# Two graph-attention layers: steps in pairs, 28 gathers in a row, scans and hand-over without TensorE

## The chip, the cores and the metric

One Trainium2 chip, one core of it. The metric is device time in microseconds of one execution; lower is better. Engines: PE (TensorE), DVE (VectorE), ACT (ScalarE), POOL (GpSimd), SP (SyncE, which here only issues DMAs). Each has its own instruction stream, and they meet only through semaphores.

## The reference, cut to what matters

12500 nodes with 256 features, 200000 edges sorted by destination. Layer norm and ReLU, then two graph-attention layers (4 heads of 64), GELU after each, and the input added at the end.

```
def gat(h_in, W, a_s, a_d, b, src, dst, n):      # src, dst: edges and one self loop per node
    h = (h_in @ W).reshape(n, 4, 64)
    e = leaky_relu(sum(h * a_s, -1)[src] + sum(h * a_d, -1)[dst], 0.2)
    ex = exp(e - segment_max(e, dst)[dst])
    alpha = ex / segment_sum(ex, dst)[dst]
    return segment_sum(h[src] * alpha[:, :, None], dst).reshape(n, 256) + b
```

## The kernel before, in words

A prologue computes, for all nodes, a row of 264 values (4 heads of 64 features, one logit as source and one as destination each) into a table in memory, and lays out the edge lists. Then each layer runs 112 steps. A step takes one chunk of 1792 edges (128 partitions x 14 slots) against one window of 128 destination nodes.

For each step POOL issues 14 indirect gathers (L510), each fetching the source rows of one slot, 128 rows. Before them it waits for `sum_done` of four steps earlier, which frees the buffer, and for the step's edge list. SP loads in one serial order, per step: the edge list, the destinations (`dst_b`, 448 KB), the scan marks, in layer 1 the input rows, and the window's own rows (`self_row`).

The maximum per destination, which the softmax needs, is found by scans: DVE scans along the 14 slots of each partition (L894, L896); TensorE transposes the run ends into rows; DVE scans these over the 128 partitions (L919, L921); TensorE transposes the carries back. `falls` then gives logit minus maximum, ACT takes the exponential, DVE (10 slots, L880) and ACT (4 slots, L581) scale the gathered rows, and TensorE sums them per destination: 14 products of a one-hot matrix with the gathered rows (L1158; fp32, so each is two instructions). The logits of destinations reach the edges by a second one-hot, four bf16 products (L1129, which signal `ad_done`).

A window's nodes can have edges in the chunk before. So what a step has summed for the last node goes to the next step: `total` times a one-hot `heir` on TensorE (L1168).

The engines run a software pipeline over five roles, one step apart: known, landed, weighed, finished, stored. Each engine's body lists its work in a fixed order, four steps per loop iteration (`NB` = 4 buffers), with four iterations of filling and draining per layer. `t.done(k)` is the semaphore count of k steps ago.

Of the kernel before, what the change touches and what calls it, by code (L numbers as in the profile page):

```python
# [13 lines left out]
P = 128  # L14
# [9 lines left out]
def two_layer_graph_attention(nc, x, src, dst, edge_attr, W0, a_src0, a_dst0, b0, W1, a_src1, a_dst1, b1, out):  # L24
# [4 lines left out]

    N, D = x.shape  # L30
# [12 lines left out]
    NB = 4  # L43
# [5 lines left out]
    PARTS = [(0, 4), (4, 7), (7, 10), (10, SLOTS)]  # L49
    DVE_PARTS = 3  # L50
# [9 lines left out]
    with ExitStack() as ctx:  # L60
# [17 lines left out]
        bank = [ctx.enter_context(nc.psum_tensor(f"bank{i}", [P, 512], F32)) for i in range(8)]  # L78

        carries = bank[1][:, 2 * P:2 * P + 2 * H]  # L80
        edge_w = bank[2][:, 0:SLOTS * H]
        numbers = bank[2][:, P:2 * P]

        rows_all = sb("rows_all", [P, NB, SLOTS, ROW])
        G = [rows_all[:, u] for u in range(NB)]
# [46 lines left out]
        T_CHUNK, T_BASE, T_CLAMP = range(3)  # L132
        steps_i = sb("steps_i", [P, 3, 2 * STEPS], I32)
        quads_f = sb("quads_f", [P, 1])
        quads_i = sb("quads_i", [P, 1], I32)
        rounds = sb("rounds", [P, 1], I32)
# [11 lines left out]
        edge = [sb(f"edge{u}", [P, 5, SLOTS]) for u in range(NB)]  # L148
        mark = [sb(f"mark{u}", [H, 4, P]) for u in range(NB)]
        dst_b = [sb(f"dst_b{k}", [P, CH], I16) for k in range(2)]  # L150
        self_row = [sb(f"self_row{u}", [P, ROW]) for u in range(NB)]
        x_row = [sb(f"x_row{u}", [P, D]) for u in range(NB)]
        dloc = sb("dloc", [P, SLOTS])
        node = sb("node", [P, 1])
        onehot = [sb(f"onehot{k}", [P, SLOTS, P]) for k in range(2)]
# [4 lines left out]
        logit_p = sb("logit_p", [P, QUADS * (P + SQ)], BF16)  # L160
        part = [logit_p[:].rearrange("p (q w) -> p q w", q=QUADS)[:, :, j * 2 * H:(j + 1) * 2 * H].rearrange("p q (k h) -> p q k h", h=H) for j in range(3)]
        node_logit = sb("node_logit", [P, SLOTS * SQ])
        logit_r = sb("logit_r", [P, 2, H])
        PITCH = SLOTS + 1
        turn = sb("turn", [P, H * PITCH + 1])
        value = sb("value", [P, 2, H, PITCH])
        ahead = sb("ahead", [P, H, PITCH])
        behind = sb("behind", [P, H, PITCH])
        run_max = sb("run_max", [P, H, PITCH])
        RP = P + 3  # L170
        runs = sb("runs", [H, 2 * RP])
        carry = sb("carry", [H, 2, P])
        of_node = sb("of_node", [P, 2, H, SLOTS])
        known = sb("known", [P, H, SLOTS])
        reach = sb("reach", [P, 2, H, SLOTS])
        reached = sb("reached", [P, H, SLOTS])
        pre = sb("pre", [P, 2, H, SLOTS])
        logit = sb("logit", [P, 2, H, SLOTS])
# [1056 lines left out]
```

## Time and profile before

| what | value |
|---|---|
| median of the runs (lowest to highest) | 5337.95 us (5337.48 to 5339.63) |
| profiled execution, whole / span in the trace | 5324.98 us / 5323.2 us |
| granted TensorE clock, mean | 0.732 of full speed |
| busy: PE / DVE / ACT / POOL | 54% / 66% / 42% / 58% |
| gathers on POOL | 3136 |

Times are microseconds from the start of the span; an engine's busy time counts only its instructions, not its waits. A releaser is what ended an idle time. "issue" means that the profile shows nothing that was waited for, "remote" that the releaser isn't among the recorded work. Ends of matmuls are modelled. In timelines equal instructions in a row are one line (xN).

### The profile page before, as it was taken

How to read it: one execution, taken by the hardware profiler on the slowest of the kernel's cores; microseconds unless marked ns; L12 is line 12 of the kernel's file. 1: busy time of each engine (PE TensorE's matmuls, PEld its weight loads, DVE VectorE, ACT ScalarE, POOL GpSimd, SP SyncE). 2: the span in 40 equal slices, each digit the busy share in tenths (PEclk: the TensorE clock that was granted, in tenths of full speed). 3: DMA queues.
4: the chain of work that ended last, by engine and by line, in shares of the span. 5: the costliest groups of instructions: out<-in, count | busy, mean ns of one | idle time of the engine just before them, and what ended most of it. 6: DMA issues, size and time to landing. Idle time of an engine off the chain costs nothing. (4 is left out here: it accounts for less than half of the span.)

```text
span 5323.2 us, 63382 instructions
## 1 busy us (share of the span) xinstructions
PE 2875.4 (54%) x9790; PEld 1949.7 (37%) x9790; DVE 3530.1 (66%) x12390; ACT 2248.2 (42%) x7167; POOL 3063.8 (58%) x3189
## 2 busy tenths in 40 slices
PE   6366656666666666666534445445445445444454
PEld 5244434444444444444323333333333233233333
DVE  5477677767777676777556666666666666666666
ACT  4244444444444444444424434434434434334434
POOL 3466666666666666666365555555555555555553
PEclk9777777777777777777767777777777777777777
DMA  6444444444444444444244444444444444444442
GB/s 213 126 124 124 123 127 126 123 124 126 125 123 122 123 124 123 125 125 123 82 117 125 124 123 127 126 122 126 125 123 126 124 124 125 123 126 124 124 127 79
DMA packets 342190, 661.78 MB, mean 124 GB/s; under 512 B 99106, under 2 KB 211530, under 8 KB 341914
## 3 DMA queue, kind: packets, MB, share of 16 engines
q0 software_dynamic: 151056, 429.17, 30.6%
q1 hardware_dynamic: 128952, 172.16, 11.1%
q10 hardware_dynamic: 62018, 59.05, 3.2%
q14 instruction: 156, 1.28, 0.1%
q8 instruction: 8, 0.13, 0.0%
HBM read 597.44 MB, written 62.65 MB: 124 GB/s over the span
## 5 line engine op out<-in xcount | busy, mean ns | idle before, releaser
L510 POOL DMA_INDIRECT rows_all<-table,edge x3136 | 3022.7, 964 | 2181.5 <-issue 1135.2
L1158 PE MATMUL bank<-rows_all,onehot 128*128 128x264 f32 x6272 | 1976.8, 477 | 155.5 <-remote 107.1
L1158 PEld LDWEIGHTS bank<-rows_all,onehot 128*128 128x128 f32 x6272 | 1463.2, 240 | 632.6 <-issue 223.5
L581 ACT ACTIVATE rows_all<-rows_all 128x64 f32<-128x64 f32 x3584 | 882.3, 337 | 18.6 <-issue 14.4
L1139 PE MATMUL bank<-ident,ahead 128*4 128x128 f32 x224 | 82.2, 367 | 1354.5 <-DVE behind L896 1103.8
L937 DVE TENSOR_SCALAR weight<-bank 128x4 f32<-128x4 f32 x224 | 36.1, 161 | 1085.3 <-remote 999.5
L880 DVE TENSOR_TENSOR rows_all<-rows_all,bank 128x768 f32<-128x768 f32 (+1 forms) x672 | 658.2, 1034 | 0.0
L594 ACT ACTIVATE share<-node_d 128x8 f32<-128x8 f32 x224 | 46.7, 209 | 1329.3 <-DVE node_d L966 1319.8
L905 DVE TENSOR_TENSOR onehot<-bank,dloc 128x1792 f32<-128x1792 f32 x224 | 453.5, 2024 | 173.1 <-remote 120.7
L1139 PEld LDWEIGHTS bank<-ident,ahead 128*4 128x4 f32 x224 | 18.4, 82 | 1439.4 <-DVE ahead L894 970.7
L628 ACT ACTIVATE row<-bank 128x264 f32<-128x264 f32 x112 | 43.7, 390 | 1155.6 <-remote 1138.6
L1168 PE MATMUL bank<-total,heir 128*128 128x264 f32 x448 | 272.4, 711 | 387.9 <-DVE total L1005 188.2
L620 ACT ACT_TABLE_LOAD x224 | 287.4, 1283 | 181.6 <-ACT row L628 72.8
L1176 PE MATMUL bank<-ident,act_o 128*128 128x128 f32 x224 | 68.4, 402 | 437.9 <-ACT act_o L620 349.7
L1168 PEld LDWEIGHTS bank<-total,heir 128*128 128x128 f32 x448 | 112.1, 311 | 489.9 <-DVE total L1005 300.4
L594 ACT ACT_TABLE_LOAD x222 | 284.8, 1283 | 3.9
L1129 PE MATMUL bank<-onehotT,logit_p 128*128 128x448 bf16 x896 | 220.8, 372 | 36.0 <-issue 21.1
L603 ACT ACTIVATE own_part<-self_row,share 128x64 f32<-128x64 f32 x896 | 239.1, 357 | 0.0
L599 ACT ACTIVATE old_part<-bank,share 128x65 f32<-128x65 f32 x896 | 208.2, 316 | 11.8
L1176 PEld LDWEIGHTS bank<-ident,act_o 128*128 128x128 f32 x224 | 30.3, 186 | 487.4 <-ACT act_o L620 245.2
L1019 DVE SCALAR_TENSOR_TENSOR mean_o<-summed,inv,bias 128x64 f32<-128x64 f32 x896 | 196.1, 279 | 8.0
L620 ACT ACTIVATE act_o<-mean_o 128x256 f32<-128x256 f32 x224 | 93.3, 416 | 195.7 <-DVE mean_o L1019 107.4
(167 smaller groups left out, 3780.8 us busy)
## 6 DMA issues: line engine op xcount, KB each, us to landing
dst_b<-dst_row SPq DMA_DIRECT2D x224, 448.0 KB
rows_all<-table,edge POOLq DMA_INDIRECT x3136
self_row<-table SPq DMA_DIRECT2D x224, 132.0 KB
table<-row ACTq DMA_DIRECT2D x113, 132.0 KB
x_row<-in_x_dram SPq DMA_DIRECT2D x112, 128.0 KB
out_dram<-y_out ACTq DMA_DIRECT2D x112, 128.0 KB
act_pad<-act_o ACTq DMA_DIRECT2D x112, 128.0 KB
table<-row ACTq DMA_DIRECT2D x24, 528.0 KB, 3.8
```

What stands on the lines that cost most here:

```text
L510: nc.gpsimd.indirect_dma_start(out=G[u][:, j, :], out_offset=None, in_=table[L][0:N, :], in_offset=bass.IndirectOffsetOnAxis(ap=index[:, j ...
L581: last = nc.scalar.activation(G4[t.u][:, j, h, 0:C], G4[t.u][:, j, h, 0:C], ACT.Copy, scale=G4[t.u][:, j, h, C:C + 1])
L594: nc.scalar.activation(share[:], node_d[:], ACT.Exp).then_inc(s["share_ready"], 1)
L599: last = nc.scalar.activation(old_part[:, h, :], bank[5][:, h * HW:h * HW + C + 1], ACT.Copy, scale=share[:, 1, h:h + 1])
L603: last = nc.scalar.activation(own_part[:, h, :], self_row[t.u][:, h * HW:h * HW + C], ACT.Copy, scale=share[:, 0, h:h + 1])
L620: nc.scalar.activation(act_o[t.half][:], mean_o[:], ACT.Gelu).then_inc(s["act_ready"], 1)
L880: nc.vector.tensor_tensor(rows[:, :, 0:C], rows[:, :, 0:C], wide(edge_w[:, t0 * H:t1 * H], 2, C), ALU.mult).then_inc(s["weighted"][nth], 1)
L905: nc.vector.tensor_tensor(onehot[t.half][:], wide(numbers, 1, SLOTS), wide(dloc[:], 2, P), ALU.is_equal).then_inc(s["onehot_ready"], 1)
L1019: last = nc.vector.scalar_tensor_tensor(out=mean_o[:, h * C:(h + 1) * C], in0=summed[:, h, :], scalar=inv[:, h:h + 1], in1=bias[:, t.L, h ...
L1129: last = nc.tensor.matmul(bank[0][:, 0:SLOTS * SQ], logit_p[:, q * P:(q + 1) * P], of[:, q], start=(q == 0), stop=(q == QUADS - 1))
L1158: last = nc.tensor.matmul(bank[3 + t.half][:, 0:ROW], onehot[t.half][:, j, :], G[t.u][:, j, :], start=(j == 0), stop=(j == SLOTS - 1))
L1168: nc.tensor.matmul(bank[5][:, 0:ROW], heir[:], total[:].rearrange("p h c -> p (h c)"), start=True, stop=True).then_inc(s["old_done"], 1)
```

## The change

The unit of the pipeline becomes a pair of two steps. There are two pairs in the four buffers, and the roles are known, landed, finished, multiplied, stored, one pair apart.

- POOL issues the 28 gathers of a pair in a row. Before them it waits for `sum_done` of two pairs ago and for `ad_done` of the pair before, in layer 0 also for transposes and rows of earlier pairs.
- The run ends reach rows, and the carries come back, by 32x32-block transposes on DVE with small copies and additions on four partitions; TensorE's transposes for them go.
- The hand-over goes through memory: `total` is stored, and one row of it is loaded into `old_row`, twice per pair. The `heir` product on TensorE goes.
- TensorE per iteration: next rows, all sums of the landed pair, transposes of outputs, logits of the known pair, so that its results are used one iteration later.
- DVE, ACT: most operations cover both steps; the one-hots of edges have one buffer per pair; DVE scales 20 of 28 slots, ACT 8. Normalizing becomes two 512-wide operations.
- SP's loads join the pipeline, in the order shown.

```diff
-    PARTS = [(0, 4), (4, 7), (7, 10), (10, SLOTS)]
-    DVE_PARTS = 3
+    PS = 2 * SLOTS
+    PAIRS = NB // 2
+    PARTS = [(0, 4), (4, 9), (9, SLOTS), (SLOTS, 20), (20, PS)]
+    DVE_PARTS = 4
+    PRE = 4
...
+            def hand_over(t, k):
+
+                sp.wait_ge(s["total_ready"], t.step(k, 0))
+                nc.sync.sem_inc(hands_begun, 1)
+                sp.dma_start(hand[k][0:P, :], total[:, k].rearrange("p h c -> p (h c)")).then_inc(s["hand_stored"][k], 16)
+                heir = sp.value_load(steps_i[0:1, T_HEIR, bass.ds(t.first + k, 1)], min_val=0, max_val=P)
+                sp.wait_ge(s["hand_stored"][k], t.k * 16 + 16)
+                nc.sync.sem_inc(hands_begun, 1)
+                sp.dma_start(old_row[0:1, 1 - k], hand[k][bass.ds(heir, 1), :]).then_inc(s["old_landed"][1 - k], 16)
...
+            def sp_body(stored_, multiplied, finished, landed, known_):
+                if known_:
+                    load_edges(known_)
+                    load_nodes(known_)
+                if finished:
+                    load_inputs(finished)
+                    hand_over(finished, 0)
+                if known_:
+                    load_own(known_, 0)
+                    load_own(known_, 1)
+                if finished:
+                    hand_over(finished, 1)
...
-                        pool.wait_ge(s["sum_done"], t.done(4))
-                        pool.wait_ge(s["edge_landed"][u], t.landed(16))
+                        pool.wait_ge(s["ad_done"], t.done(1))
+                        if L == 0:
+                            pool.wait_ge(s["actT_done"], t.done(3))
+                            pool.wait_ge(s["row_done"], t.done(4))
+                        pool.wait_ge(s["sum_done"], t.done(2))
+                        pool.wait_ge(s["edge_landed"][v], t.landed(32))
...
+            def ends_to_rows(t):
+                dve.wait_ge(s["ahead_ready"], t.done(0))
+                dve.wait_ge(s["behind_ready"], t.done(0))
+                dve.wait_ge(s["ends_t_ready"], t.done(1))
+                nc.vector.tensor_copy(ends[:, 0:2, 0:H], ahead[:, :, SLOTS - 1].rearrange("p (s h) -> p s h", h=H))
+                nc.vector.tensor_copy(ends[:, 2:4, 0:H], behind[:, :, 0].rearrange("p (s h) -> p s h", h=H)).then_inc(s["ends_ready"], 1)
...
+                nc.vector.transpose(ends_t[:].rearrange("p b w -> p (b w)"), ends[:].rearrange("p b w -> p (b w)")).then_inc(s["ends_t_ready"], 1)
...
+                for q in range(QUADS):
+                    last = nc.vector.tensor_copy(rows_h[:, :, q * SQ:(q + 1) * SQ], ends_t[q * SQ:q * SQ + H, :, :])
+                last.then_inc(s["rows_h_ready"], 1)
...
+            def carries_back(t):
...
+                for q in range(QUADS):
+                    last = nc.vector.tensor_tensor(carry[q * SQ:q * SQ + H].rearrange("h (a s) i -> h a s i", s=2), run[:, q], m[:, q], ALU.add)
+                last.then_inc(s["carry_ready"], 1)
+                dve.wait_ge(s["carry_ready"], t.done(0))
+                dve.wait_ge(s["reach_ready"], t.step(1, 1))
+                nc.vector.transpose(carry_t[:].rearrange("p b w -> p (b w)"), carry[:].rearrange("p b w -> p (b w)")).then_inc(s["carry_t_ready"], 1)
...
+            def node_shares(t, k):
+                own = logits_of(t)[:, k]
+                old = old_row[:, k].rearrange("p (h c) -> p h c", h=H)
+
+                dve.wait_ge(s["old_landed"][k], t.k * 16 + 16)
...
+            def dve_body(stored_, multiplied, finished, landed, known_):
+                if multiplied:
+                    residual(multiplied)
+                if finished:
+                    maxima_of_nodes(finished)
+                    node_shares(finished, 0)
+                if landed:
+                    logits_of_edges(landed)
+                if finished:
+                    node_totals(finished, 0)
+                if landed:
+                    scan_runs(landed)
+                    ends_to_rows(landed)
+                    scan_partitions(landed)
+                if finished:
+                    node_shares(finished, 1)
+                if landed:
+                    carries_back(landed)
+                    falls(landed)
+                if finished:
+                    node_totals(finished, 1)
+                if landed:
+                    one_hots_of_edges(landed)
+                    for nth in range(DVE_PARTS):
+                        weigh(landed, nth)
+                if finished:
+                    node_means(finished)
+                if known_:
+                    if not landed:
+                        load_bias(known_)
+                    one_hots_of_nodes(known_)
+                    logit_parts(known_)
...
+            def pe_body(stored_, multiplied, finished, landed, known_):
+                if multiplied:
+                    next_rows(multiplied)
+                if landed:
+                    for n in range(len(PARTS)):
+                        sum_up(landed, n)
+                if finished:
+                    transpose_act(finished)
+                if known_:
+                    logits_to_edges(known_)
```

ACT's body becomes: outputs and rows of earlier pairs, `shares` of step 0, stores, `shares` of step 1, then one exponential and 32 scalings (`weigh_last`) for the landed pair, and one GELU of 512 columns for the finished pair. A DVE operation waits for its predecessor's semaphore where it reads its result, as before.

## Rows read from the trace of the kernel before

**Rows 1.** The page, its first part: busy time by engine.
```profile
PE 2875.4 (54%) x9790; PEld 1949.7 (37%) x9790; DVE 3530.1 (66%) x12390; ACT 2248.2 (42%) x7167; POOL 3063.8 (58%) x3189
```

**Rows 2.** Waits: engine, line, what ended it; us in total, times, longest.
```profile
DVE weight L937 <- remote: 999.5, 179, 10.0
...
DVE value L886 <- DMA rows_all<-table,edge: 41.1, 4, 17.2
```

**Rows 3.** Timeline of POOL, layer 0: start, us, operation, idle time before it.
```profile
1501.21 0.94 POOL L510 DMA_INDIRECT rows_all<-table,edge  x1 [5.31 <-PE bank L1158]
...
1518.81 0.95 POOL L510 DMA_INDIRECT rows_all<-table,edge  x1 [0.30 <-issue]
1523.12 0.94 POOL L510 DMA_INDIRECT rows_all<-table,edge  x1 [3.37 <-remote]
```

**Rows 4.** Timeline of PE, the same step and the start of layer 1.
```profile
1515.15 2.05 PE L1158 MATMUL bank<-rows_all,onehot 128*128 128x264 f32 x8
1517.03 0.92 PE L1129 MATMUL bank<-onehotT,logit_p 128*128 128x448 bf16 x4
...
2697.88 2.05 PE L1158 MATMUL bank<-rows_all,onehot 128*128 128x264 f32 x8
2708.15 1.65 PE L1129 MATMUL bank<-onehotT,logit_p 128*128 128x448 bf16 x4 [8.22 <-issue]
```

**Rows 5.** Timeline of DVE in four windows.
```profile
209.39 0.22 DVE L992 TENSOR_TENSOR value<-reached,known 128x56 f32<-128x56 f32 x1 [1.18 <-issue]
...
213.59 0.22 DVE L1000 TENSOR_TENSOR fall<-logit 128x56 f32<-128x56 f32 x1 [1.13 <-DVE logit L996]
...
1513.74 0.18 DVE L869 CAST logit_p<-logit_r 128x32 bf16<-128x32 f32 x1
1513.96 0.19 DVE L871 TENSOR_TENSOR logit_p<-logit_r,logit_p 128x32 bf16<-128x32 f32 x1
...
1522.32 0.16 DVE L937 TENSOR_SCALAR weight<-bank 128x4 f32<-128x4 f32 x1 [5.90 <-remote]
...
2722.25 0.16 DVE L937 TENSOR_SCALAR weight<-bank 128x4 f32<-128x4 f32 x1 [9.98 <-remote]
```

**Rows 6.** Timeline of POOL at the starts and the end of the layers.
```profile
180.46 1.04 POOL L510 DMA_INDIRECT rows_all<-table,edge  x1 [126.66 <-issue]
...
260.09 0.94 POOL L510 DMA_INDIRECT rows_all<-table,edge  x1 [8.78 <-remote]
...
2643.54 0.94 POOL L510 DMA_INDIRECT rows_all<-table,edge  x1 [68.41 <-issue]
...
2723.12 0.94 POOL L510 DMA_INDIRECT rows_all<-table,edge  x1 [9.57 <-remote]
...
5257.11 0.94 POOL L510 DMA_INDIRECT rows_all<-table,edge  x1 [0.30 <-issue]
```

**Rows 7.** Timeline of POOL in a step of layer 1.
```profile
3532.20 1.36 POOL L510 DMA_INDIRECT rows_all<-table,edge  x1 [0.30 <-issue]
...
3546.33 0.99 POOL L510 DMA_INDIRECT rows_all<-table,edge  x1 [5.27 <-DMA edge<-edges]
```

**Rows 8.** Windows, layer 0: us; busy of PE, PEld, DVE, ACT, POOL; clock, DMA.
```profile
1000.00:1900.00 900.00, 551.43 (x1837) 370.44 (x1836) 631.96 (x2208) 414.79 (x1341) 562.51 (x585) 0.74 0.45 124
```

**Rows 9.** Groups by line and shape: busy us, mean ns | idle before, releasers.
```profile
L510 POOL DMA_INDIRECT rows_all<-table,edge x3136 | 3022.7, 964 | 2181.5 <-issue 1135.2 <-DMA edge<-edges 711.8 <-remote 199.9
...
L972 DVE STREAM_TRANSPOSE node_logit<-bank 128x448 f32<-128x448 f32 x224 | 143.8, 642 | 0.0
...
L853 DVE COPY runs<-runs 4x1 f32<-4x1 f32 x224 | 31.2, 139 | 1.2 <-DVE carry L926 1.2
```

**Rows 10.** The chain that ended last, near its end: start, us, what.
```profile
5315.98 1.68 DMA act_pad<-act_o
```

**Rows 11.** Timeline of SP's queue at the start of layer 1.
```profile
2712.24 0.70 SPq L368 DMA_DIRECT2D edge<-edges  x1
```

**Rows 12.** Timeline of ACT in the step of rows 3.
```profile
1505.11 3.91 ACT L581 ACTIVATE rows_all<-rows_all 128x64 f32<-128x64 f32 x16
```

More of the change, by code:

```diff
@@ L159, in two_layer_graph_attention @@
         QUADS = P // SQ
[L160 to L163, printed above, removed]
+        logit_p = sb("logit_p", [P, 2, QUADS * (P + SQ)], BF16)
+        part = [logit_p[:].rearrange("p s (q w) -> p s q w", q=QUADS)[:, :, :, j * 2 * H:(j + 1) * 2 * H] for j in range(3)]
@@ L303, in pipeline @@
+                with eng.Fori(0, last) as r:
                     counts = {}
-                    for j in range(NB):
+                    for j in range(PAIRS):
                         run(r, j, counts)
                 counts = {}
-                for j in range(NB):
-                    run(rounds_, j, counts, n=NB - j)
-        CONSTS, ALL_CONSTS = 9, 17
+                for j in range(ALONG):
+                    run(last, j, counts, n=ALONG - j)
+        CONSTS, ALL_CONSTS = 9, 19
         WHOLE, LAST = [P] * GROUP, [P, REST - P]
@@ L434, in _ @@
             pool.dma_start(table[0][N:NPAD, :], zero[:]).then_inc(zero_stored, 16)
+            for k in range(2):
+                pool.dma_start(hand[k][P:P + 1, :], zero[0:1, :]).then_inc(zero_stored, 16)
             link(nc.gpsimd.memset(turn[:], -BIG))
@@ L650, in act_body @@
-                if weighed:
-                    weigh_last(weighed)
-                if stored_:
-                    store(stored_)
+                    store_rows(stored_, 1)
+                if multiplied:
+                    store_outputs(multiplied, 0)
+                if finished:
+                    shares(finished, 1)
+                if multiplied:
+                    store_outputs(multiplied, 1)
+                if landed:
+                    exponentials(landed)
+                    weigh_last(landed)
@@ new lines, in one_hots_of_nodes @@
+                for k in range(2):
+                    dve.wait_ge(s["onehotT_ready"], t.step(k, 1))
+                    nc.vector.tensor_scalar(node[:, k:k + 1], node_f[:], steps[:, F_BASE, bass.ds(t.first + k, 1)], None, ALU.add
+                                            ).then_inc(s["node_ready"], 1)
+                dve.wait_ge(s["edge_landed"][t.h], t.landed(32))
+                dve.wait_ge(s["run_ready"], t.done(1))
+                nc.vector.tensor_copy(turn[:, 0:2 * H * PITCH].rearrange("p (s h t) -> p s h t", h=H, t=PITCH)[:, :, :, 1:SLOTS],
+                                      wide(edge[t.h][:, :, E_TURN, 1:SLOTS], 2, H)).then_inc(s["turn_ready"], 1)
@@ L860, in logit_parts @@
+                for k in range(2):
+                    dve.wait_ge(s["dst_landed"][k], t.k * 16 + 16)
+                    dve.wait_ge(s["node_ready"], t.step(k, 0))
+                    dve.wait_ge(s["ad_done"], t.done(1))
+                    nc.vector.tensor_scalar(onehotT[k][:].rearrange("d t e -> d (t e)"), dst_b[k][:], node[:, k:k + 1], None, ALU.is_equal
+                                            ).then_inc(s["onehotT_ready"], 1)
             def logit_parts(t):
-                of = logits_of(t.u)
@@ L982, in falls @@
[L982 to L988 removed]
+                dve.wait_ge(s["carry_t_ready"], t.done(1))
```

732 lines of the change are left out of this document (377 added, 355 removed).

## Prediction

> **What bounds the kernel now.** I read the busy shares first, then the waits, then the timelines of single steps. No engine is full: DVE, the busiest, works 66% of the span [rows 1]. So the bound is a cycle of waits, and the list of waits names it [rows 2]: DVE's L937, the first reader of a step's edge sums, waits 999.5 us for "remote", a releaser that the profile can't place, while gathered rows are waited for only 4 times, 41.1 us in all (L886).
>
> The timelines show what "remote" is. In one step of layer 0 POOL issues its 14 gathers from 1501.21 to 1519.76 and starts the next run at 1523.12 [rows 3]. TensorE's last matmuls of the edge sums (L1158, 8 of 28) end at 1517.20 and its logits (L1129) at 1517.95 [rows 4], yet DVE's L937, which waits for nothing but those sums, starts at 1522.32 [rows 5]. The result was finished and not seen for 5.1 us; DVE saw it 2.6 us after the last gather ended, and POOL restarted 0.8 us later. The start of layer 1 shows the same at full size. POOL there issues 56 gathers without a wait, 2643.54 to 2713.55, one per 1.25 us, and its next begins at 2723.12 after 9.57 us idle [rows 6]. The last sums end at 2699.93 [rows 4], and DVE sees them at 2722.25 [rows 5], 22 us later and 8.7 us after the last gather. So while POOL gathers, late TensorE results are held back, and the hold outlasts the run the more the longer the run was: counted from the first gather the release came after 21.1 us for 14 gathers and after 78.7 us for 56. That is 1.37 us per further gather.
>
> The period is therefore gathers, plus drain, plus restart. Between the 56 gathers that open a layer and its last gather lie 108 steps: 260.09 to 2575.13 in layer 0 (the next layer's first gather had waited 68.41 us) and 2723.12 to 5258.06 in layer 1 [rows 6]. Less one last run of 17.5 us (14 x 1.25), over 107 intervals, that is 21.47 and 23.53 us per step, so 42.9 and 47.1 us for two. Layer 1 pays more since its edge list is loaded only after the release: 5.27 us of POOL's idle time end with that load [rows 7].
>
> **The change, part by part.**
>
> *Runs of 28.* By the two measured runs the release comes 21.1 + 14 x 1.37 = 40.3 us after the first gather; with 0.8 us of restart the shortest pair is 41.1 us. From below: if the drain stayed at 2.6 us, 28 x 1.25 + 2.6 + 0.8 = 38.4 us.
>
> *What must be ready at the release.* POOL now also waits for `ad_done` of the pair before, TensorE's last product of an iteration, and all 28 gathers are queued behind that wait. It needs that pair's `logit_parts` from DVE and stands in TensorE's queue behind all five parts of the sums, so DVE's whole iteration must fit into the run.
>
> DVE's busy time was 631.96 us in 900 us of layer 0 [rows 8], 15.1 us per step, 30.1 us for two. Added are two block transposes of 128x128 (unmeasured; between a 4x1 copy, 0.14 us, and the 128x448 one from PSUM, 0.64 us [rows 9]; I take 0.25 each as it has a quarter of the columns), eight small copies and additions on four partitions and two copies of run ends (0.2 each, near the smallest row), 2.5 us together. Removed are the heir one-hot and the fixed part of merged instructions: 12390 instructions over 224 steps [rows 1] are 110 for two steps, the new order has about 80, and at 0.1 us each (less than the smallest row) 30 fewer are 3 us. The two about cancel; one-hots and weighing keep their size. So 30 us of work and perhaps 3 us of waits for ACT stand against 41.1: it fits if DVE runs undisturbed.
>
> It doesn't. DVE's own results are paced too: from 209.39 to 213.59 four dependent operations of 0.22 to 0.28 us follow each other every 1.40 us [rows 5]. That was 29 us into a run of 56; 12.5 us into a short run (1513.74 and 1513.96) they still followed at 0.22 us. After the change DVE has some 72 results a pair. Its first 40 or so (node shares, logits, scans, falls) should come early and prompt; the other 25 to 30 follow at up to 1.40 us each, 35 to 42 us, if nothing frees them. The release does. I therefore expect only the end of DVE's order, `logit_parts`, to be outside: 1.0 us (five operations at about 0.2), and behind it TensorE's 8 logit matmuls, 2 x 0.92 = 1.9 us (or 2 x 1.65 = 3.3) [rows 4]. That makes a pair 41.1 + 1.0 + 1.9 = 44.0 us. If everything is inside, it is 41.1; the other end is with the rivals.
>
> *Hand-over through memory.* The carried row leaves TensorE (two matmuls) and becomes a store, a wait, and a load of one row. The nearest row is 1.68 us for a 128 KB store [rows 10], so about 3.5 us for the two, from the first `node_totals` to the second `node_shares`, behind which carries, falls, one-hots and weighing are queued on DVE. Cover: scans and end rows of the landed pair, about 4.5 us of DVE. SP is the risk: late in a long run one of its instructions takes 0.70 us [rows 11], and each issue is five or more. Then the row comes 3 us late, and what is late next is `falls`, pushed into the paced stretch. On SP the next pair's edge loads stand behind both hand-overs.
>
> *ACT.* One pair of table loads instead of two is covered work before and after; I cost it at nothing, since ACT is busy 42% [rows 1]. ACT now scales 8 of 28 slots in one string of 32 activations, 7.8 us by [rows 12], after the exponentials.
>
> *Copies.* One gather in layer 1 took 1.36 us instead of 0.95 [rows 7]; DVE built its one-hot of destinations (L857) at that time. All 3136 gathers average 0.964 us [rows 9], so today's several copies a step lengthen few, and I leave 1.25 us per gather. 
>
> **The sum.** 180.46 (first gather) + 2 x (41.1 + 34.7) + 68.4 + 65.1 = 465.6 us, and 108 cycles: 465.6 + 108 x 44.0 = 5218 us against a span of 5323.2. Break-even is a cycle of 45.0 us. The profiled run took 5324.98 us, 13 us under the median of 5337.95 us of the runs shown; adding the 14.8 us from span to median gives 5230 us.
>
> **Rivals** (times as medians).
> 1. *All inside the run*: cycle 41.1, 4920 us. For it: DVE's 30 us. Against: the pacing. Chance 0.25.
> 2. *ACT's scales are held like TensorE's results*, so that the last part of the sums (8 matmuls, 2.05 us), four transposes (half of that, 1.0) and the logits (1.9 to 3.3) run after the release: 46.0 to 47.4, 5450 to 5600 us, slower. For it: in layer 0 ACT's 16 activations end at 1509.02 [rows 12], and TensorE's last part, which needs them, starts only at 1515.15 [rows 4]. It decides when ACT's 32 are seen later than about 35 us into the run. Chance 0.19.
> 3. *Pacing reaches the falls*: the hand-over comes late, nine more results are paced before the one-hots, and about 8 us of weighing follow the release: cycle 52, 6100 us (5700 to 6500). Chance 0.15.
> 4. *Copies lengthen gathers*: ten at 0.41 us on the shortest cycle, 45.2, about 5360 us. Chance 0.04.
> 5. *The drain does not grow*: cycle 38.4, about 4620 us. The 56-gather run speaks against it. Chance 0.04.
>
> **How the numbers follow.** My forecast has 0.33; with cycles of 43.0 to 44.9 its own range is 5120 to 5330 us. 0.2% either way, 10 us, is about what a measurement here can tell. Faster: rivals 1 and 5 and 0.28 of the forecast, 0.57; same: 0.04 at the forecast's upper end; slower: the rest, 0.39. The range runs from just under rival 1, 4880, to the beginning of rival 3, 5760, which leaves out rival 5 and most of rival 3.
>
> **What would show it.** POOL runs of 28 gathers some 35 us long, then about 5 us of drain; DVE's first instruction of `maxima_of_nodes` near the release; pairs 43 to 45 us apart in both layers, so that layer 1 gains and layer 0 does not. It is wrong if weighing or one-hots run later than 5 us after the last gather (rival 3), if TensorE's last eight sums start only at the release (rival 2), or if POOL's idle time still ends with the edge load.

## The result: slower by 6.5%

The changed kernel takes 5684.95 us (median of 8 runs, 5676.28 to 5691.33) against 5336.85 us for the kernel before, run alternately with it: ratio 1.0652, 95% interval 1.0640 to 1.0664. The profiled execution took 5678.83 us, its span 5676.9 us, 353.7 us more than the span before.

No engine became fuller. The first part of the page after, beside [rows 1]: DVE, TensorE, ACT and POOL are all busy for less time than before, in a longer span, and DVE has a quarter fewer instructions.

```profile
PE 2305.5 (41%) x8446; PEld 1763.6 (31%) x8446; DVE 3371.6 (59%) x9431; ACT 2100.2 (37%) x6495; POOL 3058.5 (54%) x3195
```

So it is again a cycle of waits. The list of waits after (engine, tile, line, what ended it: us in total, times, longest), the counterpart of [rows 2]:

```profile
ACT rows_all L671 <- issue: 1368.3, 1363, 1.8
...
POOL rows_all L600 <- PE psum L1297: 1019.9, 81, 15.2
PE psum L1311 <- remote: 1009.6, 70, 58.5
...
DVE weight L1119 <- PE psum L1311: 650.9, 112, 17.9
...
POOL rows_all L600 <- DMA edge<-edges: 128.1, 1, 128.1
...
DVE no_old L1136 <- DMA old_row<-hand: 26.4, 18, 3.8
```

POOL now waits 1019.9 us for TensorE's logits (L1297), which stand behind all the sums of a pair. DVE's first reader of the edge sums (L1119) goes on as soon as TensorE has them, where before the releaser could not be placed; the "remote" has moved one engine upstream, to TensorE's sums (L1311). ACT's scales (L671) lose 1368.3 us in 1363 pieces of about 1 us that no wait explains. Two things did vanish: the edge list is waited for once, at the start, and the row that is handed over through memory (L1136) is waited for 26.4 us in the whole run; another 46.7 us of idle time at that line have no releaser in the profile, so it is at most 0.7 us a pair.

One pair of layer 0 shows the chain. POOL's timeline (start, us, operation, idle time before it), and the first and last starts of pairs in both layers, as in [rows 3] and [rows 6]:

```profile
268.58 0.94 POOL L600 DMA_INDIRECT rows_all<-table,edge  x1 [16.67 <-issue]
...
1525.77 0.94 POOL L600 DMA_INDIRECT rows_all<-table,edge  x1 [12.40 <-issue]
...
1561.43 0.95 POOL L600 DMA_INDIRECT rows_all<-table,edge  x1 [0.30 <-issue]
1575.33 0.95 POOL L600 DMA_INDIRECT rows_all<-table,edge  x1 [12.95 <-PE psum L1297]
...
2836.16 0.94 POOL L600 DMA_INDIRECT rows_all<-table,edge  x1 [12.58 <-PE psum L1297]
...
3032.98 0.94 POOL L600 DMA_INDIRECT rows_all<-table,edge  x1 [15.25 <-PE psum L1297]
...
5569.79 0.94 POOL L600 DMA_INDIRECT rows_all<-table,edge  x1 [13.08 <-PE psum L1297]
```

The run of 28 lasts 36.6 us, and then POOL stands for 12.95 us. Between the first and the last pair shown of each layer lie 53 pairs: (2836.16 - 268.58) / 53 = 48.4 us in layer 0 and (5569.79 - 3032.98) / 53 = 47.9 us in layer 1, against 42.9 and 47.1 before. Layer 0 pays nearly all of it.

What ACT did in that pair:

```profile
1538.56 5.69 ACT L671 ACTIVATE rows_all<-rows_all 128x64 f32<-128x64 f32 x23
1545.31 0.35 ACT L671 ACTIVATE rows_all<-rows_all 128x64 f32<-128x64 f32 x1 [1.05 <-issue]
...
1556.54 0.35 ACT L671 ACTIVATE rows_all<-rows_all 128x64 f32<-128x64 f32 x1 [1.04 <-issue]
```

Twenty-three of the 32 scales follow each other every 0.25 us; the last nine come one at a time, mostly 1.40 us apart, though nothing is waited for. The last ends at 1556.89. TensorE, whose last part of the sums needs exactly that:

```profile
1543.97 11.11 PE L1311 MATMUL psum<-rows_all,onehot 128*128 128x264 f32 x40 [17.54 <-issue]
1565.68 6.86 PE L1311 MATMUL psum<-rows_all,onehot 128*128 128x264 f32 x16 [10.60 <-remote]
1572.38 0.60 PE L1321 MATMUL psum<-ident,xg 128*128 128x128 f32 x4
1572.82 1.68 PE L1297 MATMUL psum<-onehotT,logit_p 128*128 128x448 bf16 x8
```

It goes on at 1565.68, 8.8 us after ACT's last scale ended, 3.3 us after the last gather ended, and 39.9 us after the first gather. That is the release. Over the 102 pairs in the middles of the layers (51 in each) it came 39.97 us after the first gather and 4.4 us after the last one's end, on average. How early ACT was differs: its last scale ended 35.2 us after the first gather in layer 0 and 39.5 us in layer 1 (means), there in 38 of 51 pairs less than 1 us before the sums went on. So in most pairs of layer 1 ACT itself was not done until the gathers had drained.

In the pair shown DVE had ended its own order ten microseconds before the release. That is not the rule: in 71 of the 102 pairs its last logit part (L984) ended after the release, as in the next pair, where the sums go on at 1614.82. In all 102 it ended before the sums did. DVE in both pairs, then TensorE in the second:

```profile
1555.18 0.27 DVE L984 TENSOR_TENSOR logit_p<-logit_r,logit_p 128x64 bf16<-128x64 f32 x1 [0.27 <-DVE logit_p L982]
1572.58 0.17 DVE L1119 TENSOR_SCALAR weight<-psum 128x8 f32<-128x8 f32 x1 [17.13 <-PE psum L1311]
...
1614.93 0.23 DVE L984 TENSOR_TENSOR logit_p<-logit_r,logit_p 128x64 bf16<-128x64 f32 x1
```
```profile
1614.82 6.19 PE L1311 MATMUL psum<-rows_all,onehot 128*128 128x264 f32 x16 [8.82 <-ACT rows_all L671]
```

So the pair shown first is 39.9 us to the release, 6.7 of sums, 0.4 until the logits, 1.7 of logits, 0.8 of restart: 49.5 of the 49.56 us from 1525.77 to 1575.33. The average pair is 48.2.

Why 16 instructions take 6.86 us, 0.43 each, when 40 took 11.11, 0.28 each, is in the windows (us; busy time of PE, PEld, DVE, ACT, POOL; granted TensorE clock; share of DMA; GB/s):

```profile
1543.90:1555.00 11.10, 11.03 (x40) 8.90 (x40) 8.99 (x17) 2.79 (x9) 8.55 (x9) 0.82 0.41 110
1565.60:1572.40 6.80, 6.72 (x17) 5.18 (x18) 0.00 (x0) 1.91 (x2) 0.00 (x0) 0.54 0.19 54
```

After 10.60 us without a matmul the granted clock is 0.54, close to the lower of its two levels, 1.2 GHz; in the first stretch it was 0.82.

### The profile page after: what moved, and what is told of

Read it like the earlier page. It is cut to its first block and busy times, and to the rows that moved or that the text cites. A ratio compares the mean times of both kernels' runs of the same rounds, so it can differ in the third digit from the quotient of the medians.

```text
span 5676.9 us, 58844 instructions
## 1 busy us (share of the span) xinstructions
PE 2305.5 (41%) x8446; PEld 1763.6 (31%) x8446; DVE 3371.6 (59%) x9431; ACT 2100.2 (37%) x6495; POOL 3058.5 (54%) x3195
## 5 line engine op out<-in xcount | busy, mean ns | idle before, releaser
L1311 PE MATMUL psum<-rows_all,onehot 128*128 128x264 f32 x6272 | 1878.4, 470 | 3251.3 <-issue 1172.0
L1311 PEld LDWEIGHTS psum<-rows_all,onehot 128*128 128x128 f32 x6272 | 1469.7, 238 | 3662.2 <-issue 2591.0
L671 ACT ACTIVATE rows_all<-rows_all 128x64 f32<-128x64 f32 x3584 | 1019.2, 339 | 1376.5 <-issue 1368.3
L1113 DVE TENSOR_TENSOR rows_all<-rows_all,psum 128x1024 f32<-128x1024 f32 x448 | 634.9, 1478 | 0.0
L1107 DVE TENSOR_TENSOR onehot<-psum,dloc 128x1792 f32<-128x1792 f32 x224 | 442.3, 2013 | 53.0 <-remote 38.6
L689 ACT ACTIVATE share<-node_d 128x8 f32<-128x8 f32 x224 | 46.7, 208 | 986.9 <-DVE node_d L1155 570.9
L1119 DVE TENSOR_SCALAR weight<-psum 128x8 f32<-128x8 f32 x112 | 18.6, 166 | 650.9 <-PE psum L1311 650.9
L966 DVE TENSOR_SCALAR onehotT<-dst_b,node 128x1792 bf16<-128x1792 int16 x224 | 151.7, 693 | 187.9 <-remote 118.7
L693 ACT ACTIVATE hn<-old_row,share 128x65 f32<-128x65 f32 x896 | 239.0, 338 | 15.9
L697 ACT ACTIVATE hn<-self_row,share 128x64 f32<-128x64 f32 x896 | 234.8, 333 | 0.0
L1297 PE MATMUL psum<-onehotT,logit_p 128*128 128x448 bf16 x896 | 190.8, 356 | 29.0 <-issue 16.1
L995 DVE TENSOR_REDUCE of_node<-w_a 128x112 f32<-128x336 f32 x224 | 150.8, 712 | 0.0
```

The lines of the kernel that those rows point to most:

```text
L671: last = nc.scalar.activation(G4[t.h][:, j, h, 0:C], G4[t.h][:, j, h, 0:C], ACT.Copy, scale=G4[t.h][:, j, h, C:C + 1])
L689: nc.scalar.activation(share[:, k], node_d[:, k], ACT.Exp).then_inc(s["share_ready"], 1)
L693: last = nc.scalar.activation(old_part[:, k, h, :], old_row[:, k, h * HW:h * HW + C + 1], ACT.Copy, scale=share[:, k, 1, h:h + 1])
L697: last = nc.scalar.activation(own_part[:, k * H + h, :], self_row[t.h][:, k, h * HW:h * HW + C], ACT.Copy, scale=share[:, k, 0, h:h + 1])
L966: nc.vector.tensor_scalar(onehotT[k][:].rearrange("d t e -> d (t e)"), dst_b[k][:], node[:, k:k + 1], None, ALU.is_equal).then_inc(s["oneh ...
L995: nc.vector.tensor_reduce(of_node[:, k].rearrange("p a h t -> p (a h) t"), node_logit[k][:].rearrange("p (t c) -> p t c", c=SQ)[:, :, 0:6 ...
```

## The experiments

The theory, formed from these rows: during a run of gathers each engine gets some number of instructions through promptly, then one per 1.4 us or so, and what is late in an engine's order is seen only at the release. Twenty-eight in a row make the run long enough for ACT's string of 32 to fall into that. The rival: the other parts of the change (DVE's transposes, the memory hand-over, results a pair ahead) cost the time, and the run's length does not matter. On the chip of `e5_split`, `e6_dve_all_split` and `e7_half_sums` the kernel before took 5455.5 us, on the others 5324 to 5333, so ratios are compared within one chip.

**`e1_dve_all`: all 28 slots scaled on DVE, none on ACT.**

```
-    DVE_PARTS = 4
+    DVE_PARTS = 5
...
-                    weigh_last(landed)
...
-                pe.wait_ge(s["act_weighted"] if part == DVE_PARTS else s["weighted"][part], t.done(0))
+                pe.wait_ge(s["weighted"][part], t.done(0))
```

> The changed kernel, with DVE scaling all 28 slots and ACT none. Theory (ACT's last scales are held until the gathers have drained, and 16 sum matmuls, transposes and logits then run in the open): everything is ready at the release, so a pair takes 39.9 us to the release and 0.8 us of restart, 40.7 to 41.5 us instead of about 48.3; 108 cycles plus 466 us give 4860 to 4950 us, ratio to the kernel before 0.91 to 0.93. DVE's 8 more slots cost it 2.4 us, inside its idle 17 us. Rival 1 (long runs hold back TensorE's work itself, whoever scales): no change against the changed kernel, 5650 to 5700 us. Rival 2 (DVE is close to its limit in the paced stretch): slower than the changed kernel, over 5700 us.

5530.83 us, ratio 1.0379 (1.0353 to 1.0405). ACT's string is worth 2.7 points of the 6.5, and the expectation of a gain fell, as did the ranges of both rivals: the theory had a second victim that it did not name. TensorE's timeline:

```profile
1500.37 12.01 PE L1301 MATMUL psum<-rows_all,onehot 128*128 128x264 f32 x45 [17.26 <-DVE rows_all L1103]
1513.99 0.38 PE L1301 MATMUL psum<-rows_all,onehot 128*128 128x264 f32 x1 [1.62 <-issue]
1516.80 0.38 PE L1301 MATMUL psum<-rows_all,onehot 128*128 128x264 f32 x1 [2.42 <-issue]
...
1522.39 4.15 PE L1301 MATMUL psum<-rows_all,onehot 128*128 128x264 f32 x8 [2.21 <-issue]
```

With its input now early, TensorE itself does 45 of 56 instructions without a gap, three more 2.8 us apart, and the other eight back to back after the release. Of 102 middle pairs the string breaks in 81, each time after 44 to 46 sums, at 30 to 40 us into the run. Pairs average 46.8 us in layer 0 and 46.5 in layer 1.

**`e2_act4`: four slots on ACT (16 scales, as before), 24 on DVE.**

```
-    PARTS = [(0, 4), (4, 9), (9, SLOTS), (SLOTS, 20), (20, PS)]
+    PARTS = [(0, 4), (4, 9), (9, SLOTS), (SLOTS, 24), (24, PS)]
```

> The changed kernel, with ACT scaling 4 of 28 slots (16 activations) and DVE 24. If ACT is slowed only after some number of instructions in a run (in the changed kernel the 24th of its 32 activations is the first that comes late), all 16 are issued and seen in time: a pair of about 41 us, 4860 to 4990 us. If ACT's completion is held whenever it comes late in the run, 8 sum matmuls at 0.44 us, transposes 0.4, logits 1.7 and the restart 0.8 follow the release at 39.9: 46.3 us in layer 0, about 5400 to 5480 us. If ACT doesn't matter: 5650 to 5700 us.

5531.76 us, ratio 1.0382 (1.0357 to 1.0407), on the chip of `e1_dve_all` and equal to it. None of the three expected ranges was met: ACT's 16 scales take 3.93 us without a gap, as the first one supposed, but TensorE again stops after 44 or 45 sums. Once ACT's string is short enough, making it shorter gives nothing.

**`e3_before_dve_all`: the kernel before with all 14 slots of a step on DVE.** The same edit, on the kernel before.

> The kernel before, with DVE scaling all 14 slots of a step and ACT none. Theory: before the change TensorE's late part still ended inside the run (1517.2 of a release at 1522.3), so taking ACT out moves nothing that waits: ratio 0.99 to 1.01. Rival (ACT's late scales already cost time before): faster by 2 to 5%.

5298.94 us, ratio 0.9939 (0.9916 to 0.9961), as the theory expected. In runs of 14 ACT's string costs 0.6%, in runs of 28 2.7 points. Most of what `e1_dve_all` gave back belongs to the long run.

**`e4_half_gathers`: `e1_dve_all` with 7 of 14 slots gathered.** It leaves out the other half of the gathers; those slots keep what they held. All else is done on 28 slots.

```
-                            for j in range(SLOTS):
+                            for j in range(SLOTS // 2):
...
-                dve.wait_ge(s["landed"][2 * t.h], t.landed(16 * SLOTS))
+                dve.wait_ge(s["landed"][2 * t.h], t.landed(8 * SLOTS))
```

> Like the first kernel (DVE scales all), but only 7 of 14 slots of each step are gathered, the other slots hold zeros at the start and whatever the passes leave in them; all other work is kept. Theory (with ACT out, the period is the gathers' run and its drain): the release comes about 20.7 us after the first gather, and DVE's iteration of about 35 us becomes the bound: 4250 to 4400 us. Rival (the period is DVE's or TensorE's chain already): 4850 to 4950 us, no change against the first.

4645.28 us in a single run, where the kernel before takes 5332.48. TensorE does all 56 unbroken, in all 102 middle pairs, and its next sums wait only for DVE's weighing:

```profile
1536.38 15.69 PE L1303 MATMUL psum<-rows_all,onehot 128*128 128x264 f32 x56 [17.56 <-DVE rows_all L1105]
...
1552.34 1.68 PE L1289 MATMUL psum<-onehotT,logit_p 128*128 128x448 bf16 x8
```

The size was wrong: I expected DVE's 35 us to set the pair, and it is 37.4 in layer 0 and 40.5 in layer 1. Chain by chain, in the pair shown: about 19 us from the logits through DVE's first weighed part, 15.7 of sums and 2.0 to the end of the logits. So the changed order has a floor of its own: 37 us in layer 0, under the 40.7 of release and restart, but 40.5 in layer 1, level with them.

**`e5_split`: the changed kernel, one pause.** POOL waits, ahead of the pair's 15th gather, until the first 14 have landed. This undoes the run of 28 and nothing else.

```
+                            if k == 1:
+                                pool.wait_ge(s["landed"][2 * v], t.landed(16 * SLOTS))
```

> The changed kernel as it is (ACT scales 8 slots), but POOL waits before a pair's second 14 gathers until its first 14 have landed. Theory (what costs is the length of the run: each engine gets some 50 instructions through promptly per run, and after that about one per 1.4 us until the gathers have drained): the pause of about 2 us in the middle drains the first half, ACT's 32 scalings and TensorE's sums get through, and a pair costs two runs of 19 to 21 us plus what is left at the end: 42 to 44 us, 5000 to 5230 us. Rival (the late work depends on the time since the pair's first gather or on its place in the order, not on the length of a run): the second run holds as the first did, the pause is added: 50 us, 5750 to 5900 us.

5329.79 us, ratio 0.9766 (0.9745 to 0.9787): an added wait turns 6.5% slower into 2.3% faster, on the chip on which the kernel before is slow; this kernel was not run on another. POOL in one pair:

```profile
1528.95 0.94 POOL L603 DMA_INDIRECT rows_all<-table,edge  x1 [8.98 <-issue]
...
1549.21 0.94 POOL L603 DMA_INDIRECT rows_all<-table,edge  x1 [2.59 <-DMA rows_all<-table,edge]
...
1572.15 0.94 POOL L603 DMA_INDIRECT rows_all<-table,edge  x1 [5.34 <-PE psum L1300]
```

The pause costs 2.59 us and this pair is 43.2; the average is 45.0, above the 42 to 44 that were expected. ACT is let through at the pause: 19 scales from 1541.72 without a gap, two slow ones, and the last 11 back to back from 1548.94, when the first 14 have drained. The rival theory is out: with the long run undone, what is left of the change gains.

**`e6_dve_all_split` and `e12_split_again`: pause, and all slots on DVE.** The two edits together; the second is the same kernel on another chip.

> DVE scales all 28 slots, ACT none, and POOL pauses between the two halves as in the run before. Theory (length of the run): 41.5 to 43 us a pair, 4950 to 5120 us, under the kernel before. Rival: as the version without the pause or worse, 5530 to 5700 us.

> The kernel with all slots on VectorE and a pause after 14 of 28 once more, because the ratio of 0.9636 is from a chip on which the kernel before took 5455 us. If both kernels suffer alike from such a chip: 0.960 to 0.967 on one where the kernel before takes 5330 us. If the kernel before alone suffered there: 5250 to 5280 us, ratio 0.98 to 0.99, and the 4 slots on ScalarE (0.9743) are then a gain of 1% or so.

5255.84 us, 0.9636 (0.9620 to 0.9652), beside `e5_split`, with pairs of 44.3 us on average where at most 43 were expected; then 5184.67 us, 0.9735 (0.9717 to 0.9754). Neither expectation of the repeat was met: both kernels are faster there, the kernel before by more. With `e10_act4_split` it is the fastest kernel of this study that does all the work, 2.7% under the kernel before on that chip. Against `e5_split` on one chip, ACT's string still costs 1.3 points. TensorE and POOL in `e12_split_again`:

```profile
1546.68 15.75 PE L1304 MATMUL psum<-rows_all,onehot 128*128 128x264 f32 x56 [16.30 <-DVE rows_all L1106]
...
1562.70 0.76 PE L1290 MATMUL psum<-onehotT,logit_p 128*128 128x448 bf16 x3
1564.54 0.35 PE L1290 MATMUL psum<-onehotT,logit_p 128*128 128x448 bf16 x1 [1.08 <-issue]
...
1570.18 0.55 PE L1290 MATMUL psum<-onehotT,logit_p 128*128 128x448 bf16 x1 [0.88 <-issue]
```

```profile
1528.96 0.95 POOL L603 DMA_INDIRECT rows_all<-table,edge  x1 [6.65 <-PE psum L1290]
...
1550.37 0.94 POOL L603 DMA_INDIRECT rows_all<-table,edge  x1 [2.63 <-issue]
...
1571.86 0.94 POOL L603 DMA_INDIRECT rows_all<-table,edge  x1 [3.84 <-issue]
```

All 56 sums come through here, as in 74 of the 102 middle pairs; the last five logits are still 1.4 us apart. This pair is 42.9 us, of which 2.63 and 3.84 are POOL's standing; the average is 43.5.

**`e7_half_sums`: `e1_dve_all` with TensorE summing 18 of the 28 slots** (the other ten are left out of the sums).

```
+                    if (j - k * SLOTS) % 2 == 0 or j == t1 - 1:
```

> DVE scales all 28 slots, runs of 28 gathers as in the change, but TensorE sums only 18 of a pair's 28 slots (10 are left out of the sums), 36 matmul instructions instead of 56. Theory (in the version with all sums TensorE gets 45 of 56 through, then one per 1.4 to 2.8 us, and the last 8 to 11, 4.2 us, after the release): all 36 get through in the run; what is left after the release is the end of DVE's paced order and 1.7 us of logits: 42.5 to 44 us a pair, 5060 to 5230 us. If TensorE's number of instructions doesn't matter: unchanged, 5490 to 5560 us.

5360.87 us in a single run, where the kernel before takes 5455.5: above the expectation, but a ratio of 0.983 without any pause, where `e1_dve_all` had 1.038 on another chip. In time it is 3.1% less than `e1_dve_all`, and a part of that is the work left out. The 36 sums no longer stop; what then ends last is DVE's `logit_parts`:

```profile
1543.24 11.19 PE L1302 MATMUL psum<-rows_all,onehot 128*128 128x264 f32 x36 [23.20 <-issue]
1556.40 0.66 PE L1312 MATMUL psum<-ident,xg 128*128 128x128 f32 x4 [1.98 <-issue]
1560.20 2.97 PE L1287 MATMUL psum<-onehotT,logit_p 128*128 128x448 bf16 x8 [3.14 <-DVE logit_p L974]
```

So each of the three engines has work left when a run of 28 ends: take one away and the next ends last.

**`e8_more_small`: count or time?** `e2_act4` with 24 more one-column activations on ACT, in a gap early in the run in which it has nothing to do.

```
+                if landed:
+                    for n in range(24):
+                        nc.scalar.activation(idle[:, n:n + 1], zero[:, n:n + 1], ACT.Copy)
                 if finished:
                     shares(finished, 1)
```

> The kernel with 4 slots on ScalarE (ratio 1.038), with 24 one-column activations on a scratch tile put into the gap of 5.5 us in which ScalarE waits early in each run of gathers, ahead of the second half of the old rows' shares. They move nothing that is waited for. If the number of instructions that an engine has begun since the run's start decides when it goes on one at a time: ScalarE, whose first 50 or so came through promptly in the changed kernel, is now held within its 16 scales, the last of them are seen only at the release, and the time is that of the changed kernel or more, ratio 1.06 to 1.10. If only the time since the run's start decides (19.5 us in the changed kernel): the scales stay where they were and so does the time, ratio 1.03 to 1.045.

5600.26 us in a single run, where the kernel before takes 5324.28: 1.052, between the two expectations. The trace decides. ACT, in a run that began at 1530.11:

```profile
1534.60 2.06 ACT L753 ACTIVATE idle<-zero 128x1 f32<-128x1 f32 x21 [1.45 <-issue]
1537.15 0.29 ACT L753 ACTIVATE idle<-zero 128x1 f32<-128x1 f32 x2 [0.48 <-issue]
...
1544.24 1.07 ACT L694 ACTIVATE hn<-old_row,share 128x65 f32<-128x65 f32 x4 [4.95 <-remote]
...
1554.79 2.02 ACT L672 ACTIVATE rows_all<-rows_all 128x64 f32<-128x64 f32 x8 [1.02 <-ACT rows_all L706]
...
1568.06 0.35 ACT L672 ACTIVATE rows_all<-rows_all 128x64 f32<-128x64 f32 x1 [1.04 <-issue]
```

Its first gap inside a string came 6.6 us into the run, after some 30 instructions; in the changed kernel it came 18.5 us in, after 43. Then a result came 4.95 us late ("remote"), and the scales, which in `e2_act4` were done in 3.93 us, stretch from 1554.79 to 1568.41, as they do in 72 of the 102 middle pairs. That 24 instructions of no use to anyone hold up what follows rules out time alone. DVE was held up too, though nothing was added to it: its five dependent operations from `reached` to `fall` have over 1 us of gaps in 48 of 102 pairs, where `e2_act4` has 18. So what the instructions draw on may not be ACT's alone; one run can't settle that. The loss is smaller than the count theory asked for, so the count is not all of it.

**`e10_act4_split`: four slots on ACT, and the pause.**

> 4 slots on ScalarE, 24 on VectorE, and the pause after 14 of the 28 gathers. If a pause lets every engine through again, and VectorE's own work is now what sets the pair, the 1.12 us of one weighing of 4 slots that it gives up come off or are hidden: ratio 0.95 to 0.965, against 0.9636 with all slots on VectorE and 0.9766 with 8 on ScalarE. If ScalarE's scales are held in the second run of 14 as they were in the run of 28: 0.97 to 0.98.

5190.19 us, 0.9743 (0.9727 to 0.9759); `e12_split_again` has 0.9735 on a chip on which the kernel before takes the same time to 0.1%. As without the pause, four slots on ACT or none make no difference. The ratio lies in the second range, but not for its reason: ACT's 16 scales are not held, they take 3.93 us without a gap. The 0.9636 to which both ranges were tied is from the other chip.

**`e11_split_18`: all on DVE, the pause after 18 gathers.**

```
+                                if k == 1 and j == 4:
+                                    pool.wait_ge(s["landed"][2 * v], t.landed(16 * SLOTS))
+                                    pool.wait_ge(s["landed"][2 * v + 1], t.landed(16 * SLOTS) - 16 * (SLOTS - 4))
```

> All slots on VectorE, the pause after 18 gathers in place of 14. The last release of a pair stays where it was, about 42 us after its first gather. If what counts is how much each engine must do after the last pause (TensorE's last sums and VectorE's last logit parts were still held in some pairs with the pause at 14), they now all come through: pairs of 41.5 to 42.5 us, ratio 0.95 to 0.96. If the first run of 18 holds the partition scans of VectorE in its place: ratio 0.97 to 0.99. If neither, the same as at 14: 0.962 to 0.966.

5279.42 us, 0.9904 (0.9886 to 0.9923): just above the range of the case in which the longer first run holds DVE's scans. The pair from 1515.12 shows another harm: the scans are prompt, and TensorE stops after 49 sums, 7 us after the pause, then does four that are 1.4 to 2.1 us apart. Its string breaks in 71 of 102 middle pairs, with the pause after 14 in 28. The pause after 14 is the better one.

**`e13_two_pauses`: four slots on ACT, pauses after 10 and after 19.**

```
+                                if k == 0 and j == 10:
+                                    pool.wait_ge(s["landed"][2 * v], t.landed(16 * SLOTS) - 16 * (SLOTS - 10))
+                                if k == 1 and j == 5:
+                                    pool.wait_ge(s["landed"][2 * v], t.landed(16 * SLOTS))
+                                    pool.wait_ge(s["landed"][2 * v + 1], t.landed(16 * SLOTS) - 16 * (SLOTS - 5))
```

> 4 slots on ScalarE and two pauses, after 10 and after 19 of the 28 gathers, against one after 14 (0.9743). If TensorE's last sums, transposes and logits, still one at a time in some pairs, are then let through, they end before the last release and the pair falls from 43 to about 42: ratio 0.955 to 0.97. If the pauses themselves (2.6 us each) are what the pair is made of, 28 gathers at 1.25 and two pauses and a last release come to 35.0 + 5.3 + 3.5 = 43.8 before anything else: ratio 0.98 to 1.0.

5231.54 us, 0.9812 (0.9791 to 0.9832), slower than one pause. TensorE's sums, transposes and logits are unbroken in the three pairs that it sums between 1500 and 1640 us, and many pairs take 40 to 43 us, but some take 48 to 54. POOL around one that takes 46.3:

```profile
1577.89 0.95 POOL L607 DMA_INDIRECT rows_all<-table,edge  x1 [3.70 <-issue]
...
1589.16 0.94 POOL L607 DMA_INDIRECT rows_all<-table,edge  x1 [0.30 <-issue]
...
1604.09 0.94 POOL L607 DMA_INDIRECT rows_all<-table,edge  x1 [2.70 <-DMA rows_all<-table,edge]
...
1635.42 0.94 POOL L607 DMA_INDIRECT rows_all<-table,edge  x1 [6.18 <-PE psum L1304]
```

The pair begins at 1589.16, 0.30 us after the last nine gathers of the one before, as nothing was left to wait for. Nine and ten are then one run of 19, and DVE's node shares fall at its end: from 1595.62 on, operations of 0.17 us follow each other every 1.2 to 1.6 us. Of 103 pairs in the middles of the layers, 36 begin within 1.3 us of the gather before; they take 48.0 us on average and the other 67 take 42.2. So neither expectation is right, though the ratio lies in the second range: that range had every pair at 43.8 us or more. The second pause does free TensorE, and a run that joins two pairs takes the gain back.

## Why the prediction was wrong, point by point

- **What bounds the kernel, and the release: right.** 28 gathers release results 39.97 us after the first on average, where 40.3 was worked out from [rows 3 to 6]; restart is 0.8 us as assumed. The drain grows with the run: 4.4 us on average from the end of the last gather, where it was 2.6 after 14 and 8.7 after 56. The run takes 35.6 us on average and not 35.0, the drain 4.4 and not 5. In the pair shown they are 36.6 and 3.3.
- **The added operations: right in sum, small in parts.** Transposes at 290 and 311 ns (I took 250), the copies and additions on four partitions at 237 and 285 ns (200), the groups by line and shape (busy us, mean ns | idle before):

```profile
L1060 DVE TENSOR_TENSOR carry<-runs,mark 4x128 f32<-4x128 f32 x448 | 127.6, 285 | 8.0 <-issue 3.3
...
L1038 DVE COPY rows_h<-ends_t 4x128 f32<-4x128 f32 x448 | 106.2, 237 | 4.5
...
L1064 DVE STREAM_TRANSPOSE carry_t<-carry 128x128 f32<-128x128 f32 x112 | 34.9, 311 | 6.0 <-issue 2.2
```

  DVE's total fell from 3530.1 to 3371.6 us, where I had it about equal.
- **The hand-over through memory: right.** At most 73 us of waiting in all, 0.7 us a pair, so it is mostly covered by the scans, as named.
- **Only `logit_parts` and the logits lie outside: this step failed.** The half on DVE held: its end, `logit_parts`, came after the release in 71 of 102 pairs. But it cost nothing, since TensorE's last 16 sums, for which the forecast has no term, waited for the release in 101 of 102 pairs and ended later than DVE in all. I had watched the engine with the most results and let the pacing act on it alone. ACT's string of 32 met it earlier, after 17 to 24 scales, 17 to 27 us into the run. I had written that string down (7.8 us) and costed it at nothing on the ground that ACT is busy 42%, an average over the pair. From its first scale to its last it takes 18.3 us in the pair shown.
- **The second rival is what happened, and its price was the term mis-sized.** I priced the last part of the sums as 8 matmuls at 2.05 us, the part of the kernel before. But eight slots are on ACT now where there were four, each slot is two instructions, and the clock is lower after the wait: 16 at 0.43, 6.7 us. In the forecast's sum: 44.0 - 0.4 (release) - 1.0 (`logit_parts`) - 0.2 (logits) + 7.1 (sums and the transposes behind them) = 49.5, the pair shown. Over all pairs 48.2 us on average, and 465.6 + 108 x 48.2 = 5671 us, beside a span of 5676.9. The frame of the sum held, in part by luck: a layer's second pair starts 35 us after the first and not 41.1, as the first 56 gathers are again issued without a wait, and the two tails together are about 14 us longer than assumed. What the sum lacked was 5.5 us in the pair shown and 4.2 on average.
- **The range held by its width, and the evidence for the second rival was misread.** 5684.95 us lies between 4880 and 5760 only because the range was drawn wide enough to take in that rival; the forecast, 5230 us and faster, had the wrong sign, and the rival that came had 0.19. Its argument was that ACT's scales end at 1509.02 and their reader starts at 1515.15 [rows 4, rows 12]. That shows no hold: between the two TensorE was working without a gap on what stood before it in its queue. Nor was ACT held in the run of 56 that opens layer 0, where its 16 scales, 35 us into the run, follow each other as promptly as ever. They are ACT's 3rd to 18th instructions of that run; DVE was paced there from about its 28th on, 28 us into the run [rows 5]. So the kernel before already spoke against time alone, and for counting each engine's instructions. ACT's row, and TensorE's sums of rows 4's step up to its last part, which follows after two small transposes, with no idle time:

```profile
215.55 3.93 ACT L581 ACTIVATE rows_all<-rows_all 128x64 f32<-128x64 f32 x16
```
```profile
1513.51 1.50 PE L1158 MATMUL bank<-rows_all,onehot 128*128 128x264 f32 x6
```

- **My first explanation fell too.** It had ACT as the only victim; `e1_dve_all` showed TensorE's 56 sums next, and `e7_half_sums` DVE's end behind those.
- **What stays open** is the resource behind the pacing. ACT's first gap came after 30 instructions at 6.6 us (`e8_more_small`) and after 43 at 18.5 us; TensorE's after 44 to 46 sums, whether that was 30 or 40 us into the run (`e1_dve_all`); DVE's after 61 at 27 us in the pair shown, and after 27 at 28 us in the run of 56 of the kernel before. For TensorE in that kernel it looks like a count; over the engines it is neither one count nor one time. A stock that is drawn down by each instruction and slowly refilled can be fitted to ACT's two points, as any two numbers can, and was not tried on the others. All timed runs recorded a trace as well, so they can't tell whether a program that records none is paced too. In the Trainium skill, NOTIFIC — the notification-queue block, section "Overflow: three behaviours, one of which stalls the engine", the path of the records inside the block is said to push back rather than lose a record, which can throttle an engine. That would be one candidate, and no run here shows it.

## What to carry to other kernels

Ask of a longer run of gathers not only when it ends, but what each other engine must get done while it runs: count each engine's instructions in it, look for the first gap with no wait behind it, and price what comes after the gap as work after the run. A busy share of 42% covers nothing if the work is one string at the wrong place. When a change joins several edits, look for the one that can be undone by a single wait: here one pause of 2.6 us per pair turned a loss of 6.5% into a gain of 2.3%.

## What the runs showed of the hardware

- While POOL issued gathers, the other engines went on promptly for a while and then at one instruction per 1.40 us (ACT) or up to 2.8 us (TensorE), with no wait in the trace. 4.4 us after the last of 28 gathers, on average, all went on at once.
- The pacing depends also on how many instructions an engine has begun: 24 one-column activations moved ACT's first gap from 18.5 to 6.6 us into the run in the pairs shown, and TensorE's string of sums broke after 44 to 46 in every pair of `e1_dve_all` in which it broke.
- A pause of POOL until its gathers have landed costs 2.6 us, and it frees the other engines; a pair that follows without any stop undoes that (48.0 us against 42.2).
- The same two kernels differed by 2.4% (before) and 1.4% (with the pause) between two chips, so a ratio moved by one point with the chip.
